# Two GNN layers on one core: the transpose of h moved from TensorE to VectorE and DRAM

**Profiler page.** One profiled execution on the slowest core, in us unless ns is written; L12 is line 12 of the kernel. 1 busy time (PEld: TensorE's weight loads), 2 busy tenths in 40 slices (PEclk: granted clock), 3 DMA queues, 4 the chain that ended last, 5 costly groups with the idle time before them and its releaser, 6 DMA issues.

```text
span 717.3 us, 12497 instructions
## 1 busy us (share of the span) xinstructions
PE 699.8 (98%) x4230; PEld 621.6 (87%) x4230; DVE 453.9 (63%) x1132; ACT 474.7 (66%) x864; POOL 461.5 (64%) x429
## 2 busy tenths in 40 slices
PE   5988999999999999999999999999999999999997
PEld 5876898989888898888988888898898989888897
DVE  6987666756756666666766756676666754735432
ACT  5577776676776667676676676767776676745443
POOL 5968667576675666567676667766667575653443
PEclk9999999999999999999999999999999999999999
DMA  9995654256541566434662555525755145200101
GB/s 214 254 222 136 161 144 131 48 133 162 146 120 39 138 148 161 104 86 119 144 179 63 117 134 146 134 59 118 184 140 134 42 111 126 81 9 1 30 21 39
DMA packets 99711, 83.93 MB, mean 117 GB/s; under 512 B 8768, under 2 KB 91968, under 8 KB 99648
## 3 DMA queue, kind: packets, MB, share of 16 engines
q1 hardware_dynamic: 98464, 82.35, 47.8%
q10 hardware_dynamic: 1184, 0.79, 0.4%
HBM read 74.71 MB, written 8.39 MB: 116 GB/s over the span
## 4 chain that ended last, share of the span: by engine, by line
PE 92%; ACT 2%; DVE 2%; issue 1%; SPq 1%; POOL 1%; DMA 1%; DVEq 0%; ACTq 0%
PE att L936 8%; PE att L934 8%; PE att L935 8%; PE agg L934 8%; PE agg L936 8%; PE agg L935 8%; PE bank_s L934 7%; PE bank_s L936 7%; PE bank_s L935 7%; PE bank_t L934 6%; PE bank_t L936 6%; PE bank_t L935 6%; PE bank_t L1112 2%; ACT h L534 1%; DMA xs<-in_x_dram 1%
## 5 line engine op out<-in xcount | busy, mean ns | idle before, releaser
L466 POOL TENSOR_TENSOR lo<-pf,hi 128x512 fp32r<-128x512 f32 x128 | 166.0, 1297 | 187.0 <-ACT hi L639 186.9
L401 POOL TENSOR_TENSOR lo<-a_t,hi 128x512 fp32r<-128x512 f32 x124 | 160.3, 1295 | 6.9 <-ACT hi L507 5.6
L906 DVE TENSOR_TENSOR pf<-bank_s,a_t 128x512 f32<-128x512 f32 x118 | 81.4, 690 | 103.7 <-ACT bank_s L626 103.0
L936 PE MATMUL att<-v_hi,lo 128*128 128x258 f32 x512 | 144.5, 282 | 0.0
L934 PE MATMUL att<-v_hi,hi 128*128 128x258 f32 x512 | 144.4, 282 | 0.0
L935 PE MATMUL att<-v_lo,hi 128*128 128x256 f32 x512 | 144.2, 282 | 0.0
L626 ACT ACTIVATE bank_s<-bank_s,gk 128x512 f32<-128x512 f32 x118 | 77.9, 660 | 87.7 <-PE bank_s L936 86.6
L639 ACT ACTIVATE hi<-pf 128x512 fp32r<-128x512 f32 x128 | 80.8, 631 | 65.1 <-DVE pf L906 61.2
L935 PEld LDWEIGHTS att<-v_lo,hi 128*128 128x128 f32 x512 | 96.6, 189 | 4.2
L934 PEld LDWEIGHTS att<-v_hi,hi 128*128 128x128 f32 x512 | 96.4, 188 | 4.2
L934 PE MATMUL agg<-hi,h_hi 128*128 128x512 f32 x240 | 95.7, 399 | 2.5 <-POOL lo L401 2.5
(11 more groups left out here) (181 smaller groups left out, 1456.1 us busy)
## 6 DMA issues: line engine op xcount, KB each, us to landing
rows<-in_adj_dram SPq DMA_DIRECT2D x124, 256.0 KB, 4.7
nat<-in_adj_dram SPq DMA_DIRECT2D x240, 128.0 KB, 2.7
xs<-in_x_dram SPq DMA_DIRECT2D x60, 128.0 KB, 4.2
out_dram<-xs SPq DMA_DIRECT2D x60, 128.0 KB, 2.4
rows<-in_adj_dram SPq DMA_DIRECT2D x6, 128.0 KB, 3.9
xs<-in_x_dram SPq DMA_DIRECT2D x4, 64.0 KB, 2.8
xs<-in_x_dram ACTq DMA_DIRECT2D x4, 64.0 KB, 3.1
rows<-in_adj_dram ACTq DMA_DIRECT2D x2, 128.0 KB, 3.5
```

Of the source, the lines that this page charges most:

```text
L401: pool.tensor_tensor(lo[:, adj_buf(n)], a_t[:, n % RING], hi[:, adj_buf(n)], ALU.subtract).then_inc(a_lo_ready, 1)
L466: pool.tensor_tensor(lo[:, w], pf[:, t % 2], hi[:, w], ALU.subtract).then_inc(p_lo_ready, 1)
L906: dve.tensor_tensor(pf[:, t % 2], score_bank(b, t), a_t[:, (TILES * b + t) % RING], ALU.mult).then_inc(p_ready, 1)
L936: return pe.matmul(dst, l_lo, r_hi, start=False, stop=stop)
```

**Starting point.**

| What | Value |
|---|---|
| time, median of 3 runs | 719.14 us (718.99 to 719.46) |
| the profiled execution | 719.07 us, its span 717.3 us |
| TensorE busy (PE) | 699.8 us, 98% |
| VectorE, ScalarE, GpSimd busy | 453.9, 474.7, 461.5 us (63%, 66%, 64%) |
| DMA queue q1 | 82.35 MB, 47.8% of 16 engines |
| chain that ended last | PE 92%, no other above 2% |
| VectorE block transpose 128x512 (line 714) | 708 ns each, x124 |

**Reference program.**

```python
h = relu(layernorm(x))
x = x + (adj @ (h @ W + b)) / adj.sum(-1, keepdims=True)       # layer 0
h = relu(layernorm(x))                                         # the h of this change
q, k, v = h @ Wq.T + bq, h @ Wk.T + bk, h @ Wv.T + bv
w = adj * exp(q @ k.T)
x = x + (w / w.sum(-1, keepdims=True)) @ v                     # layer 1
```

**Change tried.** For batches 1 to 7, except the second half of batch 7, TensorE no longer transposes h. VectorE transposes h in 32x32 blocks into a buffer hb (steps 7 and 8 for a batch's first half, 15 and the next batch's 0 for its second); four DMAs write hb to DRAM and two read it back into h1's space as htf, with the blocks in place. ScalarE rounds htf to ht_hi and VectorE subtracts to ht_lo, in steps 10 and 1, and the z and v products stand from steps 11 and 2 on. Two loads of adjacency rows move from steps 7 and 15 to behind the new DMAs in steps 8 and 0. In the prologue some instructions change places, and four adjacency buffers serve four more tiles. Cut to its core:

```diff
+SIDE = {(6, 2): ("y", 1, 0), (6, 3): ("y", 1, 1), (10, 1): ("h", 1, 0), (10, 2): ("h", 1, 1),
+        (11, 2): ("v", 1, 0), (12, 1): ("z", 1, 0), (12, 3): ("z", 1, 1), (13, 2): ("v", 1, 1),
+        (14, 1): ("y", 1, 2), (14, 3): ("y", 1, 3), (15, 2): ("v", 1, 2), (1, 1): ("v", 0, 3),
+        (1, 2): ("h", 0, 2), (1, 3): ("h", 0, 3), (2, 3): ("z", 0, 2), (3, 1): ("z", 0, 3),
+        (3, 3): ("v", 0, 4), (4, 2): ("v", 0, 5), (5, 1): ("v", 0, 6), (5, 3): ("v", 0, 7)}
...
+        hb = sb("hb", [P, C // R, QT, R])
+        htf = h1.rearrange("p q c -> p (q c)").rearrange("p (k x) -> p k x", k=CH)
+        ht_dram = nc.dram_tensor("ht_dram", [C, Q], F32).ap()
...
+        def by_pe(a, c):
+            return a == 0 or a == B - 1 and c == 1
...
         def adj_buf(n):
-            return n % 4 if n < TILES else 2 + n % 2
+            return n % 4 if n < TILES + 4 else 2 + n % 2
...
+            def send_h(a, c):
+                sp.wait_ge(hb_ready, 2 * moved(a, c) + 2)
+                for k in range(CH):
+                    sp.wait_ge(htf_in[k], 16 * moved(a, c))
+                for g in range(G):
+                    sp.dma_start(ht_dram.rearrange("(e l) (g x) -> g l e x", l=R, g=G)[g],
+                                 hb[R * g:R * g + R].rearrange("l e k x -> l e (k x)")).then_inc(hb_out, 16)
+
+            def fetch_h(a, c):
+                sp.wait_ge(hb_out, LOAD * (moved(a, c) + 1))
+                if moved(a, c) > 0:
+                    sp.wait_ge(ht_lo_ready, nth(4, a, 2 * c - 1))
+                for k in range(CH):
+                    sp.dma_start(htf[:, k], ht_dram[P * k:P * k + P]).then_inc(htf_in[k], 16)
...
-                    if t % 4 == 3 and 4 * b + t // 4 + 7 < 4 * B:
+                    if t in (3, 11) and 4 * b + t // 4 + 7 < 4 * B:
                         load_rows(4 * b + t // 4 + 7)
+                    a, c = (b, 1) if t == 0 else (b + 1, 0)
+                    if t in (0, 8) and a < B and not by_pe(a, c):
+                        send_h(a, c)
+                        fetch_h(a, c)
+                    if t in (0, 8) and b + t > 0 and 4 * b + t // 4 + 6 < 4 * B:
+                        load_rows(4 * b + t // 4 + 6)
...
+                elif kind == "h":
+                    act.wait_ge(htf_in[n % 2], 16 * (moved(a, n // 2) + 1))
+                    act.activation(by_tile(ht_hi[:, n % 2, cols]), by_group(htf[:, n % 2]),
+                                   ACT.Copy).then_inc(ht_hi_ready, 1)
...
+            def transpose_h(a, n):
+                k = slice(2 * (n % 2), 2 * (n % 2) + 2)
+                dve.wait_ge(h1_ready, nth(KT, a, 2 * n + 1))
+                dve.wait_ge(hb_out, LOAD * moved(a, n // 2))
+                dve.transpose(hb.rearrange("p e k x -> p k e x")[:, k],
+                              h1[:, k].rearrange("p k (e x) -> p k e x", x=R)).then_inc(hb_ready, 1)
...
+                elif kind == "h" and not by_pe(a, n // 2):
+                    dve.wait_ge(ht_hi_ready, nth(4, a, n))
+                    dve.tensor_tensor(by_tile(ht_lo[:, n % 2, cols]), by_group(htf[:, n % 2]),
+                                      by_tile(ht_hi[:, n % 2, cols]), ALU.subtract).then_inc(ht_lo_ready, 1)
...
+                    if t in (0, 8):
+                        a, c = (b, 1) if t == 0 else (b + 1, 0)
+                        if a < B and not by_pe(a, c):
+                            transpose_h(a, 2 * c + 1)
...
+                    if t in (7, 15) and b + 1 < B and not by_pe(b + 1, t // KT):
+                        transpose_h(b + 1, 2 * (t // KT))
...
-                elif kind == "h":
+                elif kind == "h" and by_pe(a, n // 2):
                     pe.wait_ge(h1_ready, nth(KT, a, QT * (n // 2) + QT - 1))
...
+                elif kind == "h":
+                    return
```

More of the change, by code:

```diff
@@ L19 @@
 HALVES = 6
-SIDE = {(6, 1): ("y", 1, 0), (6, 3): ("y", 1, 1), (8, 1): ("h", 1, 0), (8, 3): ("h", 1, 1),
[4 rows of a table removed]
[L31 to L34, removed]
+SIDE = {(6, 2): ("y", 1, 0), (6, 3): ("y", 1, 1), (10, 1): ("h", 1, 0), (10, 2): ("h", 1, 1),
[4 rows of a table added]
+FIRST = {(1, 1): ("h", 0, 2), (1, 2): None, (1, 3): ("h", 0, 3), (2, 2): ("z", 0, 2), (2, 3): None}
+LAST = {(0, 1): ("v", 0, 3), (0, 3): ("h", 0, 2), (1, 1): ("h", 0, 3), (1, 2): None, (1, 3): None,
+        (2, 1): ("z", 0, 2), (2, 3): None, (4, 1): ("v", 0, 5), (4, 2): None, (4, 3): ("v", 0, 6),
+        (5, 1): None, (5, 2): ("v", 0, 7), (5, 3): None}
 SUMS = {1: [(1, 1)], 3: [(1, 2)], 4: [(1, 3)], 6: [(1, 4), (1, 5)], 8: [(1, 6)], 9: [(1, 7)], 14: [(2, 0)]}
@@ L136, in build @@
         bsum = sb("bsum", [P, 1])
-        wq_b = sb("wq_b", [P, CH, C + 2])
         bz = sb("bz", [P, CH])
@@ L142, in build @@
         w_f = xs[:, 16:18, :]
+        wq_b = hb.rearrange("p e k x -> p (e k x)").rearrange("p (k x) -> p k x", k=CH)[:, :, 0:C + 1]
         wq_f = wq_b[:, :, 0:C]
@@ L201, in build @@
         h1_ready = sem("h1_ready")
+        hb_ready = sem("hb_ready")
+        hb_out = sem("hb_out")
+        htf_in = [sem(f"htf_in{k}") for k in range(CH)]
         a_lo_ready = sem("a_lo_ready")
@@ L248, in planned, with moved, by_tile, by_group @@
             return first[t] if b == 0 and t in first else table.get(t)
+        def by_pe(a, c):
+            return a == 0 or a == B - 1 and c == 1
+        def moved(a, c):
+            return NC * (a - 1) + c
         def weight_buf(b, t):
             return t % 4 if b == B - 1 else t % 2
+        def by_tile(cols):
+            return cols.rearrange("p (k g r) -> p k g r", k=QT, g=G)
+        def by_group(cols):
+            return cols.rearrange("p (g k r) -> p k g r", g=G, k=QT)
         def half(tile, j):
@@ L440, in _ @@
                 add_b0(0, pair)
-            for n in range(8, 12):
+            for n in range(8, 11):
                 adj_lo(n)
             rstd_x1(0, 0)
+            adj_lo(11)
             rstd_x1(0, 1)
@@ L454, in _ @@
             add_bv(0, 1)
+            adj_lo(18)
             rstd_x1(0, 2)
             add_b0(1, 0)
-            adj_lo(18)
             rstd_x1(0, 3)
@@ L505, in adj_hi @@
                 act.wait_ge(a_t_ready, n + 1)
-                act.wait_ge(ah_done, max(n - 3, 0) if n < TILES else n - 1)
+                act.wait_ge(ah_done, max(n - 3, 0) if n < TILES + 4 else n - 1)
                 act.activation(hi[:, adj_buf(n)], a_t[:, n % RING], ACT.Copy).then_inc(a_hi_ready, 1)
@@ L531, in h1_relu @@
                 if n % 2 == 0:
-                    act.wait_ge(ht_done, nth(4, a, n - 1))
+                    act.wait_ge(ht_lo_ready, nth(4, a, n - 1))
                 for k in range(2):
@@ L543, in side_hi @@
                 cols = slice(Q * (n // 2), Q * (n // 2) + Q)
-                if kind == "h":
-                    act.wait_ge(ht_done, nth(4, a, n))
+                if kind == "h" and by_pe(a, n // 2):
+                    act.wait_ge(ht_done, n + 1 if a == 0 else n + 3)
                     act.activation(ht_hi[:, n % 2, cols], bank, ACT.Copy).then_inc(ht_hi_ready, 1)
+                elif kind == "h":
+                    act.wait_ge(htf_in[n % 2], 16 * (moved(a, n // 2) + 1))
+                    act.activation(by_tile(ht_hi[:, n % 2, cols]), by_group(htf[:, n % 2]),
+                                   ACT.Copy).then_inc(ht_hi_ready, 1)
                 elif kind == "z":
@@ L602, in _ @@
             h0_relu(1, 0)
+            g_split(0, 1)
             adj_hi(16)
-            g_split(0, 1)
             h0_relu(1, 1)
@@ L611, in _ @@
             row_sums(0, 7)
+            adj_hi(18)
             h0_relu(1, 2)
             h0_relu(1, 3)
-            adj_hi(18)
             row_sums(1, 0)
@@ L867, in _ @@
                 transpose_tile(n)
-            rest_of_m()
             layer0_end(0, 0)
@@ L871, in _ @@
             transpose_tile(12)
+            rest_of_m()
             transpose_tile(13)
@@ L882, in _ @@
             transpose_tile(16)
+            g_rest(0, 1)
+            transpose_tile(17)
             h0_split(1, 0)
-            transpose_tile(17)
-            g_rest(0, 1)
             for r in range(QT):
                 side_lo(("v", 0, r))
+            transpose_tile(18)
             h0_split(1, 1)
@@ L891, in _ @@
             h0_split(1, 2)
-            transpose_tile(18)
             layer0_end(0, 3)
@@ L1072, in bank_free @@
                 elif kind == "y" and n % 2 == 0:
-                    pe.wait_ge(v_lo_ready, nth(KT, a, 2 * n - 1))
+                    pe.wait_ge(v_lo_ready, nth(KT, a, 1 if n else -1))
                 elif kind == "y":
                     pe.wait_ge(x1_ready, nth(4, a, n - 1))
-                elif kind == "h" and n % 2 == 0:
-                    pe.wait_ge(x1_ready, nth(4, a, n + 1))
+                elif kind == "h" and n % 2 == 0 or kind == "z" and n == 2 and not by_pe(a, 1):
+                    pe.wait_ge(v_lo_ready, nth(KT, a, 3))
                 elif kind == "h":
@@ L1080, in bank_free @@
                 elif kind == "z" and n == 0:
```

(6 more changed lines are left out.)

**Estimate beforehand.** The prediction took TensorE to bound the loop: 719.1 us, less 11.2 us for 26 h pieces taken off it, plus 2.6 us for 13 trips through DRAM, gives 710.5 us, range 706.5 to 716.

**After the run.** Slower: a run takes 1.8% more time than it did.

The changed kernel takes 731.68 us (731.23 to 733.13, 4 runs) where the kernel before took 719.07 us beside it: a ratio of 1.018, 95% interval 1.0168 to 1.0192. It is slower by 12.6 us, and the forecast was 710.5 us.

The account below looks back on a forecast made before the run.

Parts of the forecast that it names:

- TensorE bounds the loop, and that work taken off it comes off the end: Loop, 245 to 325 us: TensorE busy 79.97 of 80 us; removing 26 h pieces was to save 11.2 us.
- 0.43 us a piece: Each h piece taken off TensorE: 0.36 us held plus 0.07 us slower matmul behind it; 26 pieces, 11.2 us.
- all other products stay, only at other steps: TensorE's remaining products in the loop: kept, only moved to other steps, with no cost entered in the sum.
- the trip through DRAM is the danger, at 0.2 us for each half: Transposed h written to DRAM and read back: allowed 0.2 us on average for each of 13 trips, 2.6 us in all.
- the 7 to 8 us estimated: One half batch's DRAM trip: four writes and two larger reads behind them, estimated at 7 to 8 us.
- The strongest way to slower: Trip over 10 us, ScalarE and VectorE wait for htf: 13 stalls, 15.6 us, 723.5 us; chance of slower 0.09.
- the 8.6 us that were forecast: Whole kernel: net gain from 719.1 to 710.5 us, 11.2 us saved less 2.6 us for the DRAM trips.

**Why the prediction was wrong.**

**That TensorE bounds the loop, and that work taken off it comes off the end: right in part.** With three of four transposes left out of the kernel before and nothing moved, the time fell from 719.22 to 715.04 us. Around the pieces the starts of the matmuls came 7.8 us sooner in sum, so the saving itself was there; for all four transposes it was even under-counted, at 0.43 us a piece, since one piece in each of six batches had held TensorE for 0.69 us. But a new wait for VectorE's output of the batch before then left TensorE idle for 0.28 us in each of six batches, 0.64 us from start to start with the slower matmul behind it, and took back 3.8 us. A TensorE at 98% had hidden another chain that stood almost as far along.

**That all other products stay, only at other steps, and so cost nothing: wrong, and this is the step that failed.** The change puts the two z pieces of a batch's second half, behind the later rounding of ht, at the end of step 2 and the beginning of step 3. They share one PSUM bank, and only 1.4 us of scores stand between them, while ScalarE's z_hi (0.67 us) and VectorE's z_lo (0.74 us) must fit there. The two places alone, and the next v piece behind them, in the kernel that still transposes on TensorE, made it slower by 11.2 us (730.21 against 718.97), with idle gaps of 0.8 us and 0.35 us in six batches. In the changed kernel a second pair was moved too close as well: the first half's first z piece, behind a v piece, left TensorE idle for 0.62 us in each of six batches, at a cost of 0.89 us with the slower matmul behind it.

**The main cause of the 12.6 us** is this wait on the one bank, lengthened by what stands ahead of z_hi and z_lo in step 2: TensorE idles for 1.93 to 1.97 us in each of six batches, and in five of them then runs for some 3.5 us at a granted clock of 0.50, 1.2 GHz. A gap costs 2.24 us from start to start, the slower matmul behind it included, and the low clock 1.58 us, 13.4 and 7.9 us in all; this more than eats the 12.1 us that the transposes of these batches save. With only ScalarE's and VectorE's work on layer 0's h moved out of step 2, the gap was 0.53 us, the clock stayed full, and the time fell from 731.68 to 720.73 us.

The Trainium skill, on the page "Perfetto Trace Analysis", section "Optimizing Tensor Performance", says that independent groups of matmuls should rotate through different PSUM banks, so that emptying one overlaps the next group. The trace agrees: the two z pieces, in one bank, left TensorE idle for 1.97 us.

**That the trip through DRAM is the danger, at 0.2 us for each half: wrong.** The trip of one half batch took some 7 us, near the 7 to 8 us estimated, and ScalarE never waited for its data. With an eighth of the bytes written and a quarter read, the kernel still took 729.88 us. What the trip did was indirect: the kernel rounds ht later to leave time for it, and puts the z pieces behind that rounding. This is read from the kernel; no run rounds earlier with the trip in place.

**The strongest way to slower, 723.5 us by late data from DRAM: wrong in its mechanism, and too small.** It foresaw stalls, but by data that came late, which no trace shows. No allowance was made for the clock, which is what turned a loss of 2.24 us at a gap into one of 3.8.

**What stays open.** With both gaps worked on (layer 0's h earlier, z pieces ahead of the v pieces) the changed kernel took 718.89 us, the same as the kernel before: the saving is then eaten by three gaps of 0.3 to 0.5 us in each of six batches, some 2.2 us a batch from start to start. Whether a placing without any of them exists, and would bring the 8.6 us that were forecast, was not tried, nor a second PSUM bank for every other z piece. Why the clock stayed full after one of the six equal gaps is not explained.

**What to carry to other kernels.**

When small products share one PSUM bank, count for each pair that is moved the work of TensorE that stands between them against the whole chain that empties the bank, including what stands ahead of it in order on ScalarE and VectorE: here 1.4 us against about 3.3 us. On a TensorE that is 98% busy, a saving counts only as far as the next wait, so look for the chains that end just behind it before adding up what goes. Price an idle gap with the clock behind it: here an idle gap of 1.97 us cost 2.2 us where the clock stayed full and 3.8 us where it fell.

**What the runs showed of the hardware.**

In the changed kernel TensorE's clock fell to half after idle gaps of 1.93 to 1.97 us in five of six batches, and in no case here after the gaps of 0.3 to 0.9 us. After a gap of 1.77 us ahead of the loop, in the kernel before, the granted clock stayed at 1.00 too.

VectorE's subtraction for ht_lo took 665 ns on average with one input in PSUM (before), and 978 ns with both in SBUF, and their columns in another order (after):

```profile
L822 DVE TENSOR_TENSOR ht_lo<-h,ht_hi 128x512 fp32r<-128x512 f32 x24 | 23.0, 978 | 10.0 <-ACT ht_hi L595 10.0
```

```profile
L764 DVE TENSOR_TENSOR ht_lo<-bank_t,ht_hi 128x512 fp32r<-128x512 f32 x26 | 17.3, 665 | 0.0
```

In the same way h_lo, with both inputs in SBUF, took from 0.38 to 1.36 us for one shape (after), and a GpSimd subtraction that ran beside two ht_lo took 1.81 us instead of 1.30. The Trainium skill, on the page "GPSIMD Engine Reference", section "Specifications", says that GpSimd's SBUF interfaces are shared with VectorE and contend with its instructions of two SBUF inputs. The trace agrees: in the changed kernel, h_lo took 0.38 to 0.43 us in the 14 of 60 cases with no GpSimd instruction beside it, and every case above 0.43 us had one; in the kernel before, ht_lo with one input in PSUM took 0.65 to 0.69 us with one beside it or not. So a subtraction that was moved from PSUM to SBUF became longer, and one on GpSimd with it. What part of the 978 ns the other column order has was not tested.
